# Splitting and joining 16-bit planes on ScalarE instead of GpSimd in a four-layer fused kernel

### What is the reference?

```python
x = L0_attn_data
x = _layernorm(x + _L0_attn_ref(x, L0_attn_weight, L0_attn_mask), axis=-1)
x = _layernorm(x + _L0_ffn_ref(x, L0_ffn_weight, L0_ffn_bias, L0_ffn_lora_A, L0_ffn_lora_B, L0_ffn_lora_start_indices), axis=-1)
x = _layernorm(x + _L1_attn_ref(x, L1_attn_Win, ...), axis=-1)
x = _layernorm(x + _L1_ffn_ref(x, L1_ffn_W, L1_ffn_b, L1_ffn_A, L1_ffn_B, L1_ffn_router_W, L1_ffn_router_b), axis=-1)
return x
```

### What was edited?

The two copies of `part_planes` and the two of `join_planes` are made by ScalarE as activations with the identity, and no longer by GpSimd. The issue of the store moves into `part_planes`. The places in ScalarE's list follow the diff: a part comes right behind its `normalise` or behind a `hold`, and `join_planes(s + 2)` at the end of a step in the first stage's last steps, or behind the two `weight_hi` and ahead of `silu_x` and `square1` in the second stage. The semaphore `parted` goes; `normed` counts three per tile of the first stage, one for the row and two for its planes. Another semaphore is split in two, with no other effect.

```diff
 def norm_count(s):
-    return s + 1
-
-
-def part_count(s):
-    return 2 * (min(s, A_END - 1) + 1)
+    return 3 * (s + 1) if s < A_END else 3 * A_END + s - A_END + 1
...
             def evacuate(s, half):
                 act.wait_ge(mm_done, mm_count(s, half))
                 if s >= 2:
-                    act.wait_ge(parted, part_count(s - 2))
+                    act.wait_ge(normed, norm_count(s - 2))
...
-            def send_planes(s):
-                act.wait_ge(parted, part_count(s))
-                act.dma_start(x1[s].rearrange("h p f -> p h f"), planes[s >= S_END][:]).then_inc(stored[s % 2], 16)
+            def part_planes(s):
+                i, out = s % 2, planes[s >= S_END]
+                act.wait_ge(normed, norm_count(s) - 2)
+                if s == 0:
+                    act.wait_ge(mm_done, mm_full(2))
+                else:
+                    act.wait_ge(stored[(s - 1) % 2], 16 * ((s - 1) // 2 + 1))
+                halves = row[:, i].bitcast(U16).rearrange("p (f h) -> p h f", h=2)
+                for part in range(2):
+                    act.activation(out[:, part], halves[:, part], ACT.Identity).then_inc(normed, 1)
+                act.wait_ge(normed, norm_count(s))
+                act.dma_start(x1[s].rearrange("h p f -> p h f"), out[:]).then_inc(stored[i], 16)
+
+            def join_planes(s):
+                act.wait_ge(x_loaded[0], 16 * x_loads(s))
+                act.wait_ge(lo_ready, split_count(s - 1))
+                halves = x_in[1][:].bitcast(U16).rearrange("p (f h) -> p h f", h=2)
+                for part in range(2):
+                    act.activation(halves[:, part], x_planes[:, part].rearrange("p k t -> p (k t)"), ACT.Identity)\
+                       .then_inc(x_turned, 1)
...
                 hold(p, 0)
+                if p > 0:
+                    part_planes(a - 2)
                 if more:
                     op_hi(p + 1, A11)
-                if p > 0:
-                    send_planes(a - 2)
                 normalise(a - 1)
...
+                part_planes(a - 1)
                 hold(p, 2)
                 if more:
                     op_hi(p + 1, S1)
                 else:
                     take_b(0, 1)
-                send_planes(a - 1)
                 extra(p)
...
                 evacuate(s, 0)
+                part_planes(s - 1)
                 if s == S_END + 1:
                     split_a()
                 evacuate(s, 1)
-                send_planes(s - 1)
+                if s + 2 >= A_END:
+                    join_planes(s + 2)
...
                 if more:
                     weight_hi(n + 1)
                 if s == A_END:
-                    send_planes(s - 1)
+                    part_planes(s - 1)
+                if s + 2 < B_END:
+                    join_planes(s + 2)
                 if s > B_END - EARLY:
                     silu_x(s - 1 - B_END + EARLY)
                 if s >= B_END - EARLY:
                     square1(s - B_END + EARLY)
...
             def root(s):
                 i = s % 2
                 pool.wait_ge(ve_ready, 2 * s + 1)
                 if s >= 2:
-                    pool.wait_ge(normed, norm_count(s - 2))
+                    pool.wait_ge(normed, norm_count(s - 2) - (2 if s - 2 < A_END else 0))
...
-            def part_planes(s):
-                pool.wait_ge(normed, norm_count(s))
-                if s == 0:
-                    pool.wait_ge(mm_done, mm_full(2))
-                else:
-                    pool.wait_ge(stored[(s - 1) % 2], 16 * ((s - 1) // 2 + 1))
-                halves = row[:, s % 2].bitcast(U16).rearrange("p (f h) -> p h f", h=2)
-                for part in range(2):
-                    pool.tensor_copy(planes[s >= S_END][:, part], halves[:, part]).then_inc(parted, 1)
-
-            def join_planes(s):
-                pool.wait_ge(x_loaded[0], 16 * x_loads(s))
-                pool.wait_ge(lo_ready, split_count(s - 1))
-                halves = x_in[1][:].bitcast(U16).rearrange("p (f h) -> p h f", h=2)
-                for part in range(2):
-                    pool.tensor_copy(halves[:, part], x_planes[:, part].rearrange("p k t -> p (k t)"))\
-                        .then_inc(x_turned, 1)
```

More of the change, by code:

```diff
@@ L459, in build @@
         bias_loaded = sem("bias_loaded")
-        x_summed, parted = sem("x_summed"), sem("parted")
+        x_summed = sem("x_summed")
         a_rows_ready = sem("a_rows_ready")
@@ L474, in build @@
         h_stored = [sem(f"h_stored{i}") for i in range(2)]
-        radius_steps, r_inv_ready = sem("radius_steps"), sem("r_inv_ready")
+        r2_ready, r_inv_ready, radius_ready = sem("r2_ready"), sem("r_inv_ready"), sem("radius_ready")
         rho_ready, mlp_loaded = sem("rho_ready"), sem("mlp_loaded")
@@ L1582, in extra @@
                 if p == 4:
-                    act.wait_ge(radius_steps, 2)
+                    act.wait_ge(radius_ready, 1)
                     act.activation(rho[:], radius[:], ACT.Tanh).then_inc(rho_ready, 1)
@@ L1596, in _ @@
             normalise(0)
+            part_planes(0)
             t_hi(2)
@@ L1599, in _ @@
             normalise(1)
-            send_planes(0)
+            part_planes(1)
             evacuate(2, 0)
-            send_planes(1)
             evacuate(2, 1)
@@ L1607, in _ @@
             normalise(2)
+            part_planes(2)
             evacuate(3, 1)
             t_hi(5)
-            send_planes(2)
             evacuate(4, 0)
@@ L1613, in _ @@
             normalise(3)
+            part_planes(3)
             evacuate(4, 1)
             t_hi(7)
-            send_planes(3)
             split_x(FIRST + 3)
             normalise(4)
+            part_planes(4)
             evacuate(5, 0)
@@ L1621, in _ @@
                 op_hi(0, j)
-            send_planes(4)
             evacuate(5, 1)
             normalise(5)
+            part_planes(5)
             evacuate(6, 0)
             evacuate(6, 1)
-            send_planes(5)
             for j in range(S1, PRODUCTS):
@@ L1661, in _ @@
             normalise(S_END - 2)
+            part_planes(S_END - 2)
             for s in range(S_END, A_END):
@@ L1668, in _ @@
                     if i == 1:
-                        if s == S_END:
-                            send_planes(s - 2)
                         normalise(s - 1)
                 evacuate(s, 0)
+                part_planes(s - 1)
                 if s == S_END + 1:
@@ L1836, in half_stats @@
                     if s < A_END + 2:
-                        dve.wait_ge(parted, part_count(s - 2))
+                        dve.wait_ge(normed, norm_count(s - 2))
                     else:
@@ L2010, in radii @@
                 after(dve.tensor_tensor(r2[:], sq_re[:], sq_im[:], ALU.add))
-                dve.tensor_scalar(r2_safe[:], r2[:], 1e-37, None, ALU.max).then_inc(radius_steps, 1)
+                dve.tensor_scalar(r2_safe[:], r2[:], 1e-37, None, ALU.max).then_inc(r2_ready, 1)
                 after(dve.tensor_scalar(is_zero[:], r2[:], 1e-30, None, ALU.is_le))
@@ L2016, in first_angle @@
                 dve.wait_ge(r_inv_ready, 1)
-                dve.tensor_tensor(radius[:], r2[:], r_inv[:], ALU.mult).then_inc(radius_steps, 1)
-                dve.wait_ge(radius_steps, 2)
+                dve.tensor_tensor(radius[:], r2[:], r_inv[:], ALU.mult).then_inc(radius_ready, 1)
+                dve.wait_ge(radius_ready, 1)
                 after(dve.tensor_tensor(r_inv[:], r_inv[:], fix[:], ALU.mult))
@@ L2727, in _ @@
                 mask(k)
[L2730 to L2734, removed]
+            for s in range(S_BEG - 1):
                 root(s)
-                part_planes(s)
             for p in range(PAIRS):
                 a = S_BEG + 2 * p
-                if p > 0:
-                    part_planes(a - 2)
                 root(a - 1)
-                part_planes(a - 1)
                 root(a)
                 if p == 2:
-                    pool.wait_ge(radius_steps, 1)
+                    pool.wait_ge(r2_ready, 1)
                     pool.tensor_tensor(r_inv[:], r2_safe[:], minus_half[:], ALU.pow).then_inc(r_inv_ready, 1)
             root(S_END - 1)
-            part_planes(S_END - 2)
             for s in range(S_END, A_END):
@@ L2754, in _ @@
                         root(s - 1)
-                part_planes(s - 1)
-                if s + 2 >= A_END:
-                    join_planes(s + 2)
             order = [("d", rotate_back(0)), ("d", rotate_back(1)), ("b", rotate), ("a", root1), ("e", root2)]
             root(A_END - 1)
-            part_planes(A_END - 1)
             for s in range(A_END, B_END):
-                if s + 2 < B_END:
-                    join_planes(s + 2)
                 root(s)
```

### Where does the old version spend its time?

How to read it: one execution, slowest core, us unless ns; L and a number is a source line. 1 busy time by engine, 2 the same in 40 slices (tenths; PEclk the granted TensorE clock), 3 DMA queues, 4 the chain that set the end, 5 groups by cost and what they waited for, 6 DMA issues and landing times.

```text
span 1663.4 us, 22807 instructions
## 1 busy us (share of the span) xinstructions
PE 1617.6 (97%) x7734; PEld 1298.9 (78%) x7734; DVE 1171.7 (70%) x2150; ACT 667.3 (40%) x987; POOL 615.5 (37%) x507
## 2 busy tenths in 40 slices
PE   9999999999999999998899999999899999999998
PEld 7877777878888888887776676666688788888886
DVE  7878887646656565675777777778867777776633
ACT  3544444433333333322345555545533333333311
POOL 4324333443333222221477777772213212221200
PEclk9999999999999999999989999999999999999999
DMA  7233333544545444632140000002546555555421
GB/s 279 84 113 121 114 101 127 170 114 132 126 111 125 113 122 116 162 92 76 42 161 26 1 1 1 1 13 95 206 146 214 192 198 190 187 195 188 134 82 51
DMA packets 140195, 196.58 MB, mean 118 GB/s; under 512 B 75954, under 2 KB 84146, under 8 KB 139826
## 3 DMA queue, kind: packets, MB, share of 16 engines
q1 hardware_dynamic: 115250, 125.92, 25.9%
q10 hardware_dynamic: 24832, 69.22, 10.8%
HBM read 105.97 MB, written 72.35 MB: 107 GB/s over the span
## 4 chain that ended last, share of the span: by engine, by line
PE 75%; DVE 10%; issue 7%; POOL 3%; ACT 3%; DMA 2%; ACTq 0%; SPq 0%; POOLq 0%; DVEq 0%
PE ps L884 14%; PE ps L886 13%; PE ps L885 13%; PE ps L1130 6%; PE ps L1072 3%; PE ps L963 2%; PE ps L965 2%; PE ps L964 2%; PE ps L1030 2%; PE ps L1120 2%; PE ps L1078 2%; PE ps L1122 2%; PE ps L1121 2%; PE ps L896 2%; PE ps L1098 1%
## 5 line engine op out<-in xcount | busy, mean ns | idle before, releaser
L2622 POOL TENSOR_TENSOR rstd<-var_eps,minus_half 128x1 f32<-128x1 f32 x96 | 87.5, 911 | 562.1 <-DVE minus_mean L1908 561.9
L884 PE MATMUL ps<-wall_x,x_hi 128*128 128x512 f32 x688 | 277.0, 403 | 8.9 <-ACT wall_x L1475 3.1
L885 PE MATMUL ps<-wall_x,x_hi 128*128 128x512 f32 x688 | 271.4, 394 | 0.0
L886 PE MATMUL ps<-wall_x,x_lo 128*128 128x512 f32 x688 | 270.9, 394 | 0.0
L884 PE MATMUL ps<-wall_y,x_hi 128*128 128x512 f32 x512 | 201.9, 394 | 0.0
L885 PE MATMUL ps<-wall_y,x_hi 128*128 128x512 f32 x512 | 199.4, 389 | 0.0
L886 PE MATMUL ps<-wall_y,x_lo 128*128 128x512 f32 x512 | 199.4, 389 | 0.0
L884 PEld LDWEIGHTS ps<-wall_x,x_hi 128*128 128x128 f32 x688 | 131.1, 191 | 39.7 <-issue 5.4
L886 PEld LDWEIGHTS ps<-wall_x,x_lo 128*128 128x128 f32 x688 | 131.2, 191 | 28.6
L885 PEld LDWEIGHTS ps<-wall_x,x_hi 128*128 128x128 f32 x688 | 131.3, 191 | 25.6
L1840 DVE TENSOR_TENSOR row<-ps,bias 128x512 f32<-128x512 f32 x128 | 87.8, 686 | 86.7 <-PE ps L886 85.4
(11 more groups left out here) (329 smaller groups left out, 3619.2 us busy)
## 6 DMA issues: line engine op xcount, KB each, us to landing
x_scratch<-row ACTq DMA_DIRECT2D x32, 512.0 KB, 2.7
x_in<-x_scratch SPq DMA_DIRECT2D x32, 512.0 KB, 3.9
out<-row ACTq DMA_DIRECT2D x32, 512.0 KB, 2.7
x_in<-in_x_t SPq DMA_DIRECT2D x29, 512.0 KB, 3.5
w_first<-in_w_t SPq DMA_DIRECT2D x56, 256.0 KB, 3.0
x_scratch<-planes_early ACTq DMA_DIRECT2D x27, 512.0 KB, 3.1
cx<-x_scratch SPq DMA_DIRECT2D x24, 512.0 KB, 4.2
x_scratch<-cx ACTq DMA_DIRECT2D x24, 512.0 KB, 3.6
```

The lines of the kernel that those rows point to most:

```text
L884: pe.matmul(bank, hi[:, k], wall[:, k, 0, cols], start=(k == 0), stop=False)
L885: pe.matmul(bank, hi[:, k], wall[:, k, 1, cols], start=False, stop=False)
L886: return pe.matmul(bank, lo[:, k], wall[:, k, 0, cols], start=False, stop=(k == KC - 1))
L2622: pool.tensor_tensor(rstd[:, i:i + 1], var_eps[:, i:i + 1], minus_half[:, 0:1], ALU.pow)\
```

### How long did it take before?

| | before |
|---|---|
| median of 3 runs | 1663.54 us (1661.25 to 1665.42) |
| profiled execution, its own time | 1665.42 us |
| span of the profile | 1663.4 us |
| PE busy | 1617.6 us, 97% |
| DVE busy | 1171.7 us, 70% |
| ACT busy | 667.3 us, 40% |
| POOL busy | 615.5 us, 37% |
| mean granted TensorE clock | 0.989 |

### What was predicted before the run?

TensorE is busy nearly throughout the touched stages, so only work it waits for counts. From 1663.5 us, 3.5 us saved in the last steps and zero in the paired products give 1660 us, range 1652 to 1668.

### What happened to the run time?

Change in run time: +0.78%.

The changed kernel takes 1676.99 us (median of 4 runs, 1675.55 to 1678.52) against 1664.48 us before (4 runs, 1661.25 to 1665.96): ratio 1.0078, 95% interval 1.0059 to 1.0096. It is slower by 12.5 us, which is 0.8% and more than the spread of the runs; 1660 us was forecast.

What follows compares the result with a forecast made beforehand.

Steps and rivals of the forecast that it cites:

- Most of the added time falls into idle time: ScalarE gains about 134 us, is still busy for under half of the span, and most of that falls into its idle time.
- 134 us were forecast: Time ScalarE gains from the moved copies, at 1.06 us for a pass over 1024 columns.
- 3.5 us saved in the last steps: End of the second dense stage: tile split early, root sooner, squares less late; 0.5 us plus 3 us saved.
- the root 2.6 us sooner: End of second dense stage: the root normalise needs comes about 2.6 us sooner, the length of two copies between the roots.
- the join at 2.1 us: End of the second dense stage: the join costs ScalarE 2.1 us ahead of the first squares.
- 3 us had been counted: End of the second dense stage: 3 us saved for the next late squares, which have no join ahead.
- Zero in the paired products, give or take 2 us: Paired products: copies ahead of a hold cost, sooner root and VectorE additions help; net zero, give or take 2 us.
- The strongest way to the other side is twenty delayed holds: Paired stage: copies delay twenty holds by 0.5 us each; with 3.5 us lost, about 1671 us; chance of slower 0.14.

### Why was the prediction wrong?

The main cause: in ScalarE's list, the copies that join two planes (the joins) were put ahead of work that others wait for. A pair of join copies takes 2.56 us. In the second dense stage it stood ahead of the split of the transposed row (`y_hi`), for which VectorE waits before it evacuates the next row, and so frees the bank that TensorE waits for; in the last steps it also stood ahead of the squares of the MLP stage. The changed kernel took 1676.99 us, 9 us above the upper end of the range of 1652 to 1668 us. With the joins moved behind the squares but still ahead of that split it took 1672.0 us, and with them behind both 1661.91 us, though all 128 copies stayed on ScalarE. So by these medians 5.0 us come from the place ahead of the squares and 10.1 us from the place ahead of the split. The kernel before took 1664.48 us; the order behind both is not told from it (ratio 0.9995, 0.9982 to 1.0007).

Below, the lag of TensorE is how much later than in the kernel before it starts the same matmul, from one profile of each kernel; times are of the kernel before.

- **"Most of the added time falls into idle time" (the step that failed).** The sum of busy time was right: 134 us were forecast and 139 us came, and ScalarE is busy for 48% of the span. But idle time was taken as a share of the span, not at the place where the copies stand. In one step of the changed kernel, near 498 us, ScalarE did sit idle for 3.6 us, ahead of a weight part that it got from VectorE. Right behind that weight part there was no idle time: before the change, `y_hi` followed it at once, and VectorE had waited 0.22 us for it. After, VectorE waited 47.5 us for `y_hi` between 340 and 640 us, against 4.2 us. It had slack: its waits for TensorE's weight products shrank from 57.6 to 27.3 us. That took up part of the delay, and TensorE lost 9.7 us from 370 to 726 us. With the joins behind that split it still lost 3.9 us there: at three places, where a new batch of adapters begins, the joins then stood, as in the changed kernel, ahead of the adapter rows that TensorE waits for (2.7 us in three waits). So 5.8 of the 9.7 us are the place ahead of the split and 3.9 us the place ahead of these rows. With only the joins on ScalarE the kernel took 1676.95 us, the whole loss; this term was missing from the sum.

- **"3.5 us saved in the last steps."** The sign was wrong. The split of the tile no longer waits for GpSimd, as forecast; it was not what TensorE needed. What counts is when the squares come. The forecast had the root 2.6 us sooner and the join at 2.1 us. For the second squares the row's shift came at 789.02 us after and 778.73 us before; with TensorE 11.5 us later at that point it came 1.2 us sooner, as the root now waited 0.75 us for VectorE's mean. The join, 2.54 us long, put the next work off by 2.6 us. The squares began at 796.56 us against 783.63 us, 1.4 us later beyond the lag. The third squares, which have no join ahead and for which 3 us had been counted, began at 814.35 us against 801.96 us, so they made up 0.5 us. TensorE lost 5.5 us from 726 to 809 us. With the joins behind the squares and behind the split, TensorE gained 5.2 us there (lag from +0.4 to -4.8 us). In both cases some 3 us, by an estimate, came through TensorE's clock, whose mean in 726 to 812 us was 0.92 before, 0.88 after, and 0.96 in that order. A saving could be had in the other order; whether it is larger than 3.5 us, one profile does not tell.

- **"Zero in the paired products, give or take 2 us."** The net was mis-sized: TensorE was 5.2 us ahead at 287 us, and 4.9 to 5.7 us in all kernels with the copies that part the planes on ScalarE, but 0.4 us behind with them on GpSimd. Some 1.9 us of it were given back by 301 us, where TensorE waits 1.8 us for the first adapter weights (0.7 us before). At the end of the kernel little of it can be told from the spread: with the parts alone on ScalarE 1662.55 us, ratio 0.999 (0.9974 to 1.0007).

- **"The strongest way to the other side is twenty delayed holds."** A slower outcome came, but not by that way. TensorE's waits for held evacuations fell from 5.1 us to 0.3 us. VectorE did wait longer for them between 100 and 300 us, 16.9 against 4.9 us, and TensorE 2.7 us for the rows that VectorE joins, but the stage came out ahead. The price does not follow from its terms either: twenty times 0.5 us, with 3.5 us lost and not saved, give 1677 and not 1671 us. That 1677 us is also what was measured is chance, as the holds cost TensorE nothing. The way that happened was never priced: the prediction looks at ScalarE's order in the paired stage and in the last steps, not in the steps of the second stage between them.

The wait of TensorE on these holds in the kernel after, 0 to 340 us:

```profile
PE ps L959 <- ACT held L1386: 0.3, 1, 0.3
```

### What carries over to other kernels?

Before work is added to an engine that is idle half of the time, ask for each place in its list what stands right behind it and who waits for that; a free slot is one whose next instruction is itself still waiting. Read one step of every stage that the new work enters, with the waits of the engines downstream. Here the joins, the same copies on the same engine, made the kernel 15 us slower at one place than at another a few instructions further down (1676.99 against 1661.91 us), and even there they stood ahead of one more piece of work that TensorE waited for. A new place is to be checked in the steps that differ from the rest too, such as the first of a batch.

### What did the runs show of the hardware?

GpSimd's copies had slowed VectorE. VectorE's groups in the paired stage, 100 to 300 us, before:

```profile
L1893 DVE TENSOR_TENSOR row<-ps,held 128x512 f32<-128x512 f32 x40 | 27.5, 687 | 8.1 <-ACT held L1390 4.9 <-PE ps L965 2.7 <-issue 0.2
L1850 DVE TENSOR_TENSOR x_lo<-x_in,x_hi 128x512 fp32r<-128x512 f32 x28 | 23.4, 835 | 11.2 <-ACT x_hi L1383 11.0
L1871 DVE TENSOR_TENSOR x_sum<-x_in 128x512 f32<-128x512 f32 x9 | 11.1, 1229 | 0.0
```

After:

```profile
L1909 DVE TENSOR_TENSOR row<-ps,held 128x512 f32<-128x512 f32 x40 | 27.5, 687 | 24.9 <-ACT held L1386 16.9 <-PE ps L961 7.2 <-ACT planes_early L1424 0.7
L1866 DVE TENSOR_TENSOR x_lo<-x_in,x_hi 128x512 fp32r<-128x512 f32 x28 | 19.1, 687 | 10.8 <-ACT x_hi L1379 10.8
L1887 DVE TENSOR_TENSOR x_sum<-x_in 128x512 f32<-128x512 f32 x9 | 6.2, 687 | 0.8 <-issue 0.8
```

The operations with both inputs in SBUF shrank from a mean of 835 and 1229 ns to 687 ns; that with one input in PSUM kept its 687 ns. It is the copies that part the planes: with these left on GpSimd and only the joins on ScalarE the means are 835 and 1314 ns, with these on ScalarE and the joins on GpSimd 688 and 686 ns. In the trace before, those that ran beside a copy took 1.39 to 1.52 us. The Trainium skill, page "SBUF — State Buffer", section "Who interferes with whom", states that a VectorE instruction with two SBUF inputs contends with a GpSimd instruction that reads SBUF, and that ScalarE never waits on anyone. These rows agree on VectorE (835 and 1229 ns against 687 ns), and ScalarE's own 1024-column split kept its length, 1059 ns before and 1061 ns after. No run here separates this relief from the new order of the parts, so that it is the cause of the 5.2 us is argued and not shown.

On ScalarE 1024 16-bit elements per partition take 1046 ns when every second one is read and they are written densely (the part), and 1346 ns when they are read densely and every second one is written (the join). The time of a 32-bit pass (1061 ns) priced the first well and the second 0.3 us too low.
